# Sending the rotated query and key rows in half stacks from SyncE's queue, with the products one period later

## The diff under test

- The stacks of units 1 to 7 are no longer started by GpSimd but by SP, between two exchanges, in two halves each: `stack_half(n, p, q)` sends only the queries (q = 0) or only the keys (q = 1) of a pair, again four DMAs, now of 32 rows x 1024 numbers (128 KB). The halves follow the exchanges of groups 8n-6 and 8n-4 (pair 0) and of 8n-2 and 8n (pair 1). Their waits are `short_done` and `rot_done` as before.
- `in_qk` counts twice as many DMAs, and every wait for it is doubled.
- `LAG` is 3: the products of group k-3 stand in period k, the projection one period later too. `RING4` is 4, and `slowT` has 4 buffers (`SLOTS`).

```diff
-LAG = 2
+LAG = 3
 SLOTS = LAG + 1
-RING4 = 3
+RING4 = 4
@@ SP
+            def stack_half(n, p, q):
+                for a in range(2):
+                    for t in range(2):
+                        head, at = 2 * p + a, HD * a + HALF * t
+                        sp.dma_start(qk[p][at:at + HALF, q, :],
+                                     roped[n % 2][HALF * head:HALF * head + HALF, q, t, :]).then_inc(in_qk[p], 16)
             for k in range(GRPS):
                 exchange(k)
+                n = unit_of(k + 6)
+                if (k + 6) % 8 == 0 and 1 <= n < UNITS:
+                    sp.wait_ge(short_done, 2 * (8 * n - 4))
+                    sp.wait_ge(rot_done, PIECES * n + 4)
+                    stack_half(n, 0, 0)
+                n = unit_of(k + 4)
+                if (k + 4) % 8 == 0 and 1 <= n < UNITS:
+                    sp.wait_ge(rot_done, PIECES * (n + 1))
+                    stack_half(n, 0, 1)
+                n = unit_of(k + 2)
+                if (k + 2) % 8 == 0 and 1 <= n < UNITS:
+                    sp.wait_ge(short_done, 2 * 8 * n)
+                    stack_half(n, 1, 0)
+                if k % 8 == 0 and 1 <= unit_of(k) < UNITS:
+                    stack_half(unit_of(k), 1, 1)
@@ PE (the same doubling where GpSimd and SP wait for in_qk)
-                        pe.wait_ge(in_qk[p], STACK * n)
+                        pe.wait_ge(in_qk[p], 2 * STACK * n)
@@ POOL
-            def stack(n, p):
-                for a in range(2):
-                    for t in range(2):
-                        head, at = 2 * p + a, HD * a + HALF * t
-                        pool.dma_start(qk[p][at:at + HALF, :, :],
-                                       roped[n % 2][HALF * head:HALF * head + HALF, :, t, :]).then_inc(in_qk[p], 16)
-                n = unit_of(k + 3)
-                if (k + 3) % 8 == 0 and 1 <= n < UNITS:
-                    pool.wait_ge(rot_done, PIECES * (n + 1))
-                    stack(n, 0)
-                n = unit_of(k - 1)
-                if (k - 1) % 8 == 0 and 1 <= n < UNITS:
-                    pool.wait_ge(short_done, 2 * 8 * n)
-                    stack(n, 1)
```

More of the change, by code:

```diff
@@ L264, in _ @@
             for p in range(PAIRS):
-                sp.wait_ge(in_qk[p], STACK * (UNITS - 1))
+                sp.wait_ge(in_qk[p], 2 * STACK * (UNITS - 1))
             sp.wait_ge(stored, 16 * 5)
@@ L857, in rotate @@
                         else:
-                            pool.wait_ge(in_qk[p], STACK * (n - 2))
+                            pool.wait_ge(in_qk[p], 2 * STACK * (n - 2))
                 x1, x2 = prod[:, e % 2, 0], prod[:, e % 2, 1]
```

## What the kernel has to compute

```python
xn = layernorm(x)
# attention: 16 heads of 64; keys and values come from a latent of 64
q = xn @ wq.T ;  lat = xn @ w_kv_down.T ;  k = lat @ w_k_up.T ;  v = lat @ w_v_up.T
q, k = q * cos + rotate_half(q) * sin, k * cos + rotate_half(k) * sin
probs = softmax(q @ k.T / 8 + causal)            # per batch and head, 1024 x 1024
attn = concat_heads(probs @ v) @ wo.T
# experts: 16 experts, sigmoid scores, the best 4 out of 2 of 4 groups, and a shared expert
moe = sum_e combine[:, e] * (silu(xn @ up_e) @ down_e) + silu(xn @ s_up) @ s_down
out = x + attn + moe
```

## Where the time went without the edit

| | |
|---|---|
| median of 3 runs | 575.53 us (569.75 to 577.24) |
| the profiled execution, its own time | 576.73 us |
| its span in the trace | 574.9 us |
| TensorE busy | 519.9 us (90% of the span) |
| VectorE busy | 445.0 us (77%) |
| ScalarE busy | 366.0 us (64%) |
| GpSimd busy | 223.5 us (39%) |

### Its profile

The page is one execution under the profiler, slowest core; times in us unless marked ns, Lnnn a source line. Parts: engine busy times, 40 slices in busy tenths (PEclk is TensorE's granted clock), DMA queues, the critical chain, the costliest instruction groups (busy, mean ns, idle before and its releaser), DMA issues.

```text
span 574.9 us, 12968 instructions
## 1 busy us (share of the span) xinstructions
PE 519.9 (90%) x4651; PEld 370.2 (64%) x4658; DVE 445.0 (77%) x921; ACT 366.0 (64%) x972; POOL 223.5 (39%) x327
## 2 busy tenths in 40 slices
PE   3899999987999999999998999998989998898974
PEld 2657777654676666667675767665667666566753
DVE  5495636348998988989897989897989898786850
ACT  2364232245787777778776777785868777776962
POOL 3004503001363645455453545463635363323332
PEclk9599999997999999999998999999999999998997
DMA  9410002402687768696968586777768776879572
GB/s 280 127 38 2 0 1 55 92 2 64 142 192 170 181 173 189 146 218 141 225 139 203 125 206 153 181 186 185 180 160 192 170 183 165 183 167 235 131 177 69
DMA packets 54144, 83.76 MB, mean 146 GB/s; under 512 B 9648, under 2 KB 49472, under 8 KB 53952
## 3 DMA queue, kind: packets, MB, share of 16 engines
q1 hardware_dynamic: 47040, 66.80, 48.0%
q0 software_dynamic: 4480, 14.68, 11.7%
q10 hardware_dynamic: 2560, 1.45, 0.8%
HBM read 5.84 MB, written 1.05 MB: 12 GB/s over the span
## 4 chain that ended last, share of the span: by engine, by line
PE 60%; DMA 19%; POOL 7%; issue 5%; DVE 4%; ACT 4%; POOLq 0%; DVEq 0%; ACTq 0%; SPq 0%
PE ps L388 19%; DMA qk<-roped 18%; PE ps L436 15%; PE ps L464 5%; PE ps L482 5%; PE ps L334 4%; POOL acc L870 3%; POOL qk L876 3%; PE ps L449 3%; PE ps L417 2%; ACT scaled L509 2%; PE ps L336 1%; PE ps L304 1%; DMA acc<-x 1%; PE ps L350 1%
## 5 line engine op out<-in xcount | busy, mean ns | idle before, releaser
L785 DVE CUSTOM_DVE_ANT_0 prob<-ps,mask 128x1024 f32<-128x1024 f32 (+7 forms) x256 | 181.1, 753 | 53.0 <-PE ps L388 50.9
L606 ACT ACTIVATE prob<-prob,negmax 128x1024 f32<-128x1024 f32 (+7 forms) x256 | 196.3, 777 | 10.5 <-DVE negmax L785 10.5
L388 PE MATMUL ps<-qk 64*128 64x512 f32 (+3 forms) x768 | 161.7, 526 | 24.1 <-DMA qk<-roped 13.2
L870 POOL TENSOR_TENSOR acc<-acc,scaled 128x256 f32<-128x256 f32 x128 | 93.3, 729 | 171.9 <-ACT scaled L509 166.8
L798 DVE STREAM_TRANSPOSE zig<-prob 128x896 f32<-128x896 f32 x128 | 134.0, 1085 | 0.0
L436 PE MATMUL ps<-fastT,latp 128*64 128x128 f32 x1792 | 114.1, 279 | 6.3 <-issue 3.9
L388 PEld LDWEIGHTS ps<-qk 64*128 64x128 f32 x768 | 65.6, 189 | 80.3 <-issue 54.2
L436 PEld LDWEIGHTS ps<-fastT,latp 128*64 128x64 f32 x1792 | 98.6, 138 | 23.3 <-issue 17.0
L509 ACT ACTIVATE scaled<-ps,rden 128x128 f32<-128x128 f32 x256 | 73.0, 368 | 56.0 <-PE ps L449 56.0
L861 POOL TENSOR_TENSOR roped<-prod 128x256 f32<-128x256 f32 x64 | 46.9, 732 | 131.3 <-DVE prod L675 131.1
L675 DVE TENSOR_TENSOR prod<-ps,rope 128x1024 f32<-128x1024 f32 x64 | 78.1, 1221 | 3.2 <-PE ps L334 1.6
(11 more groups left out here) (117 smaller groups left out, 468.8 us busy)
## 6 DMA issues: line engine op xcount, KB each, us to landing
fastT<-zig SPq DMA_DIRECT2D x256, 224.0 KB, 4.1
qk<-roped POOLq DMA_DIRECT2D x56, 256.0 KB, 6.0
qk<-roped SPq DMA_DIRECT2D x8, 256.0 KB, 4.9
acc<-x SPq DMA_DIRECT2D x2, 512.0 KB, 5.3
rope<-c_rope SPq DMA_DIRECT2D x1, 1024.0 KB, 10.8
wq_raw<-wq ACTq DMA_DIRECT2D x1, 512.0 KB, 6.4
wo_raw<-wo ACTq DMA_DIRECT2D x1, 512.0 KB, 7.4
sel_raw<-c_sel SPq DMA_DIRECT2D x1, 512.0 KB, 7.1
```

The costliest lines, as they stand in the source:

```text
L388: mm = nc.tensor.matmul(to, qk[p][half, 0, rows], qk[p][half, 1, lo:hi], start=True, stop=True)
L606: nc.scalar.activation(row, row, ACT.Exp, bias=negmax[:, col:col + 1], scale=-1.0, accum_out=den[:, col:col + 1]).then_inc(exp_done, 1)
L785: nc.vector.tensor_tensor_reduce(row_sb(k, r), row_ps(k, r), mask[:, S - width:], -1.0, 3e38, ALU.add, ALU.min, accum_out=negmax[:, col:co ...
L870: nc.gpsimd.tensor_tensor(rows, rows, scaled[k % 2][:, a], ALU.add).then_inc(ad_done, 1)
```

## Timing with the edit

The edit saved 3.8% of the run time.

The changed kernel takes 553.14 us (median of 4 runs, 551.35 to 553.47), the kernel before 576.12 (4 runs, 569.75 to 577.24). The ratio is 0.9617, 95% interval 0.9543 to 0.969: faster by 3.8%. The forecast was 557.0 us with a range of 553 to 566. The profiled execution took 553.05 us, its span is 551.2: 23.7 us less than the profiled execution before.

The account below looks back on a forecast made before the run. TensorE was taken to set the pace, its idle 19.8 us to be had. Stacks 13.2, products 3.9, clock 2.7 and start 0.2 make 20.0 off the profiled 576.73 us, 0.3 back: 557.0 us, range 553 to 566.

Parts of the forecast that it names:

- The stacks' wait: TensorE's long scores waiting for stacks (`qk`): 13.2 us go, 0.3 come back for the thin margin of unit 7.
- The products' wait: Products, a period later, no longer wait on TensorE: 3.9 us gained.
- The clock: TensorE's lower granted clock in two periods, after or with a wait, goes once the waits go: 2.7 us gained.
- GpSimd loses 56 DMA issues: 0.: GpSimd, 39% busy and mostly waiting for others, starts 56 fewer DMAs: no time gained.
- Quiet time: TensorE's idle time in periods without waits, left alone in the sum; the range goes down 3 us for it.
- The start: Period 2 loses its products, VectorE is then the later one: 0.2 us gained; a slow clock, up to 1.3, taken as 0.
- The end: One more set of products and a projection after the last scores: 0, at worst +1 us.
- halves late: Rival: a half takes more than 1.2 us behind its exchange, so a wait stays at each stack; 564 us, chance 0.10.
- VectorE takes over: Rival: half of the 13.2 us stays as VectorE's lateness; 564 us, chance 0.07.
- SP's queue full: Rival: exchanges and halves fill SP's one queue, each period lasts as long as the queue needs; 589 us, chance 0.04.
- Nothing gained at the stack: Rival: bytes are the same, so with DMA engines the limit the last half lands as late; 571 us, chance 0.07.
- The fixed cost of about 2.0 us for each DMA: Skill page's objection to halves: four one after another would take 9 us, missing their time by 4, some 60 in all.

## Review

### Why the prediction was right, and what it missed

The time lies at the low end of the range, 3.9 us under the forecast (profiled executions: 23.7 us gained, 19.7 forecast). The 3 us that the range held ready there were for idle time in quiet periods, which didn't shrink; two gains that the prediction doesn't have used them up, the drain (2.6 us) and TensorE's busy time (1.9 more than the clock's 2.7), and that they just fit in was luck. The forecast was also taken from one long execution, not from the kernel's usual time. Step by step:

- *The stacks' wait*, 13.2 us: gone, as forecast, and for the reason given, the half sent ahead; the queue, which I had moved with it, has no part in it. The last half landed 9.2 us after the first issue of its exchange (I had worked out 9.0, from the copy of `lat`). The exchange took 7.0 of them, not 6.5, the halves 2.2, not 2.5: two misses that cancel. Over all 28 halves the mean is 9.2 too, the range 8.6 to 10.2. In unit 7 the scores found their halves there as well; the 0.3 us held back were not needed in this trace, and came as 0.32 in the second.
- *The products' wait*, 3.9 us: gone. But I credited it to the lag. The run with halves and LAG 2 still has 1.9 us of it; the run with the lag alone lost all of it and yet gained nothing that the times show. So the halves removed half of it without the lag, presumably by leaving less to move beside the exchange.
- *The clock*, 2.7 us: gone. The granted clock is full (1.00) from 150.2 us to the last output add in the changed trace.
- *GpSimd loses 56 DMA issues: 0.* This step failed. The issues themselves were free (the stretch is 370.4 us with 112 of them and with none), but the drain behind them held the end: 2.6 us. It stood in the trace of before, as the 4.9 us between the last output add and the end.
- *Quiet time.* TensorE's busy time in the stretch fell by 4.6 us, not by the 2.7 of the clock. In the three periods with a lower clock it fell by 3.2. The periods that end in a wait had also been busier than they are without it: 6.33 us in the period that begins at 301.16, 6.19 here, 13 such differences of 0.06 to 0.15. That makes the other 1.3 us. Why a period that is about to wait is longer in busy time was not tried.
- *The start*, 0.2 us gained: 0.1 lost. Periods 1 to 3 take 21.70 us before (from 132.47 on) and 21.79 after (from 132.53 on). Period 2 ended 1.7 us earlier, but TensorE then met a lower clock in period 3: 0.75 on average, where it was 1.00 before. The long scores there took 3.78 us in place of 1.99, and the row maxima of group 4 started at 149.82, where the earlier trace rows has 149.68 (below). That is the slow clock that I had named, up to 1.3 us, and put at 0. It doesn't come each time: the runs with the lag alone and with one DMA on GpSimd have the same order, period 3 has the full clock in them (1.00) and period 2 the lower one (0.72 and 0.71; before 0.77), and the three periods take 21.41 and 21.42 us, 0.3 less than before. What decides where the clock falls stays open.

```profile
146.00 3.78 PE L411 MATMUL ps<-qk 64*128 64x512 f32 x8 [0.24 <-DVE negmax L808]
...
149.82 1.22 DVE L808 CUSTOM_DVE_ANT_0 prob<-ps,mask 128x1024 f32<-128x1024 f32 x1 [0.65 <-PE ps L411]
```

- *The end*, 0: from the start of period 62 to the end of the last output add 24.1 us before, 24.2 after, with one more period in it.

Of the rivals, *halves late* didn't come: each DMA of a half would have had to take 1.2 us, and it took 0.6 (2.2 us for four). *VectorE takes over* didn't come either: before the row maxima of group 8 it idles 0.58 us, where 0.6 was worked out from the earlier trace rows.

```profile
173.89 1.99 PE L411 MATMUL ps<-qk 64*128 64x512 f32 x8
...
175.91 1.23 DVE L808 CUSTOM_DVE_ANT_0 prob<-ps,mask 128x1024 f32<-128x1024 f32 x1 [0.58 <-PE ps L411]
```

*SP's queue full* didn't come: TensorE never waited on an exchange between periods 4 and 62. *Nothing gained at the stack* was right for the move between queues and wrong for the halving, which I had not kept apart.

The fixed cost of about 2.0 us for each DMA, which the prediction takes from the Trainium skill (*DMA: Bandwidth & Descriptors*, section on the anatomy of one DMA), stands there for DMAs that GpSimd issues; the halves of the change come from SP. It doesn't add up on either queue: four DMAs of a half had all landed 5.8 us after the first issue from SP and 6.6 from GpSimd (means of 28), where the estimate was 9.

### What to carry to other kernels

Where a transfer is late because its last input is late, look for the part of it that is ready earlier and send that part ahead: the bytes left at the deadline count, and here neither the queue nor the consumer's lag could stand in for that. Read the end of the span too: what follows the last output belongs to the time, and an engine that finished long ago can hold it. A wait that goes may only lengthen the next wait for the same resource, so take the sum over all waits for it.

### What the runs showed of the hardware

- GpSimd's closing DRAIN takes 0.82 us (it starts with the last add and ends 0.07 us behind it) and some 0.082 us more for each DMA that GpSimd started, for DMAs of 64 to 256 KB and whenever that was: one DMA at 1.2 us counts as well. With 56 it held the end of the program for 2.6 us, with 112 for 7.1.
- Behind an exchange of which the first DMA is issued at 0, four DMAs of 128 KB had all landed at 9.2 us in the changed kernel (mean of 28; 8.6 to 10.2); four of 256 KB from the same queue had landed at 12.2 (mean of 14; 11.4 to 13.1), and from GpSimd's queue, beside the exchange, at 12.5. The exchange took 7.5, 7.6 and 9.0 us.
